# The small operands of attention's two norms, moved from SBUF to a PSUM bank

## What was changed

Mean, variance and the Newton intermediate `s` of both norms lie in a PSUM bank that attention did not use; the guess `g`, the result `y` and the shift `m` stay in SBUF, and so does variance plus eps, which ScalarE reads. The first Newton product becomes (var + eps) x g in one operation, and the second multiplies by g, so that each of VectorE's operations on two tensors has at most one of them in SBUF. Where two are read, the order is s, g instead of g, s.

```diff
-        meanvar = [sb(f"meanvar{j}", [P, TT, 2]) for j in range(2)]
-        lnt = [sb(f"lnt{j}", [P, 6, TT]) for j in range(2)]
+        lnt = [sb(f"lnt{j}", [P, 5, TT]) for j in range(2)]
...
+        norm_bank = bank("norm_bank", [P, 2, 3, TT])
+        meanvar = [norm_bank[:, j, 0:2, :].rearrange("q x t -> q t x") for j in range(2)]
...
-                    pool.tensor_scalar(xn[j][:, t, :], h_sb[:, b % 3, t, :], lnt[j][:, 4, t:t + 1],
-                                       lnt[j][:, 5, t:t + 1], ALU.mult, ALU.add).then_inc(xn_ready[j], 1)
+                    pool.tensor_scalar(xn[j][:, t, :], h_sb[:, b % 3, t, :], lnt[j][:, 3, t:t + 1],
+                                       lnt[j][:, 4, t:t + 1], ALU.mult, ALU.add).then_inc(xn_ready[j], 1)
...
-                v, g, s, y, m = (lnt[j][:, k, :] for k in (0, 2, 3, 4, 5))
+                g, y, m = (lnt[j][:, k, :] for k in range(2, 5))
+                mean, var, s = (norm_bank[:, j, k, :] for k in range(3))
                 wait(dve, guess_ready[j], b, 2, 2)
-                dve.tensor_tensor(s, g, g, ALU.mult).then_inc(newton[j], 1)
+                dve.scalar_tensor_tensor(out=s, in0=var, scalar=EPS, in1=g, op0=ALU.add, op1=ALU.mult).then_inc(newton[j], 1)
                 wait(dve, newton[j], b, 5, 1)
-                dve.tensor_tensor(s, s, v, ALU.mult).then_inc(newton[j], 1)
+                dve.tensor_tensor(s, s, g, ALU.mult).then_inc(newton[j], 1)
                 wait(dve, newton[j], b, 5, 2)
                 dve.tensor_scalar(s, s, -0.5, 1.5, ALU.mult, ALU.add).then_inc(newton[j], 1)
                 wait(dve, newton[j], b, 5, 3)
-                dve.tensor_tensor(y, g, s, ALU.mult).then_inc(newton[j], 1)
+                dve.tensor_tensor(y, s, g, ALU.mult).then_inc(newton[j], 1)
                 wait(dve, newton[j], b, 5, 4)
-                dve.scalar_tensor_tensor(out=m, in0=meanvar[j][:, :, 0], scalar=-1.0, in1=y,
+                dve.scalar_tensor_tensor(out=m, in0=mean, scalar=-1.0, in1=y,
                                          op0=ALU.mult, op1=ALU.mult).then_inc(newton[j], 1)
```

## The computation

```python
def _layernorm(x, axis=-1, eps=1e-05):
    m = jnp.mean(x, axis=axis, keepdims=True)
    v = jnp.var(x, axis=axis, keepdims=True)
    return (x - m) / jnp.sqrt(v + eps)
...
h = _L0_tok_ref(...)
h = h + _L0_attn_ref(_layernorm(h, axis=-1), ...)
h = h + _L0_ffn_ref(_layernorm(h, axis=-1), ...)
```

## Baseline

| | before |
|---|---|
| median of 3 runs (lowest, highest) | 1792.87 us (1788.56, 1793.14) |
| profiled execution: its own time, its span | 1789.97 us, 1788.2 us |
| TensorE matmul busy, whole span | 1654.3 us (93%) |
| VectorE, ScalarE, GpSimd busy, whole span | 812.5, 761.9, 661.1 us |
| TensorE, VectorE, GpSimd busy in 215 to 1040 us (825 us) | 783.0, 517.6, 397.5 us |
| granted TensorE clock in 215 to 1040 us | 0.98 |

### Its profile

How to read it: one execution, slowest core, us unless ns; L and a number is a source line. 1 busy time by engine, 2 the same in 40 slices (tenths; PEclk the granted TensorE clock), 3 DMA queues, 4 the chain that set the end, 5 groups by cost and what they waited for, 6 DMA issues and landing times. The chain is left out here.

```text
span 1788.2 us, 32933 instructions
## 1 busy us (share of the span) xinstructions
PE 1654.3 (93%) x11552; PEld 1431.1 (80%) x11552; DVE 812.5 (45%) x2378; ACT 761.9 (43%) x2054; POOL 661.1 (37%) x895
## 2 busy tenths in 40 slices
PE   1888799999999999999999959999999999999998
PEld 1888688888988888888888847888888888888886
DVE  8995456666555766655666532211111111111111
ACT  5762255555555555455555542323232323232321
POOL 2885344545444544444544439511111111111110
PEclk9999799999999999999999979999999999999999
DMA  1342211222221222221222133210101010101000
GB/s 53 113 145 101 69 45 51 61 65 60 66 57 51 64 63 63 63 59 49 66 63 70 46 116 119 76 65 10 60 14 56 18 52 22 48 23 47 23 23 24
DMA packets 101409, 104.69 MB, mean 59 GB/s; under 512 B 17056, under 2 KB 75296, under 8 KB 101280
## 3 DMA queue, kind: packets, MB, share of 16 engines
q1 hardware_dynamic: 83712, 89.40, 16.2%
q10 hardware_dynamic: 17568, 13.63, 2.6%
HBM read 44.24 MB, written 33.55 MB: 44 GB/s over the span
## 5 line engine op out<-in xcount | busy, mean ns | idle before, releaser
L1150 DVE TENSOR_TENSOR g_lo<-g_raw,g_hi 128x512 fp32r<-128x512 f32 x128 | 100.3, 783 | 543.5 <-ACT g_hi L1142 543.5
L1139 ACT ACTIVATE g_raw<-up_bank,b 128x512 f32<-128x512 f32 x128 | 88.0, 687 | 498.1 <-PE up_bank L1170 498.1
L916 PE MATMUL shared<-xt_hi,whi 128*128 128x256 f32 x896 | 278.8, 311 | 1.8 <-DVE xt_lo L866 1.5
L721 POOL TENSOR_SCALAR probs<-probs,recips 128x128 f32<-128x128 f32 (+1 forms) x512 | 210.1, 424 | 186.6 <-DVE recips L899 186.5
L794 ACT ACTIVATE probs<-probs,neg_max 128x128 f32<-128x128 f32 (+1 forms) x512 | 227.4, 447 | 108.9 <-DVE neg_max L894 108.0
L918 PE MATMUL shared<-xt_hi,wlo 128*128 128x256 f32 x896 | 250.8, 280 | 0.0
L917 PE MATMUL shared<-xt_lo,whi 128*128 128x256 f32 x896 | 250.4, 280 | 0.0
L1168 PE MATMUL up_bank<-x_hi,up_hi 128*128 128x512 f32 x512 | 201.6, 394 | 12.2 <-POOL up_lo L1119 11.4
L1170 PE MATMUL up_bank<-x_hi,up_lo 128*128 128x512 f32 x512 | 202.9, 396 | 0.0
L1180 PE MATMUL out_bank<-down_hi,g_hi 128*128 128x512 f32 x512 | 202.6, 396 | 0.0
L1181 PE MATMUL out_bank<-down_lo,g_hi 128*128 128x512 f32 x512 | 202.5, 396 | 0.0
(11 more groups left out here) (164 smaller groups left out, 3150.1 us busy)
## 6 DMA issues: line engine op xcount, KB each, us to landing
q_t<-q_cos SPq DMA_DIRECT2D x512, 32.0 KB, 1.9
mixed<-ystage SPq DMA_DIRECT2D x32, 256.0 KB, 2.4
q_t<-q_nope SPq DMA_DIRECT2D x256, 32.0 KB, 1.8
h_dram<-h_sb SPq DMA_DIRECT2D x16, 512.0 KB, 2.8
x_dram<-x_t SPq DMA_DIRECT2D x16, 512.0 KB, 3.3
x_raw<-x_dram SPq DMA_DIRECT2D x32, 256.0 KB, 5.7
res<-h_dram SPq DMA_DIRECT2D x8, 1024.0 KB, 5.7
out<-res SPq DMA_DIRECT2D x32, 256.0 KB, 2.1
```

The source lines that it names most:

```text
L721: ins = pool.tensor_scalar(probs[:, n % RING, cols], probs[:, n % RING, cols], recips[:, n, t:t + 1], 1.0, ALU.mult, ALU.mult)
L916: pe.matmul(out, lh, rh, start=first and n == 0, stop=False)
```

## On the chip

New time over old: 0.983, so faster.

The kernel became faster: 1761.74 us (median of 4 runs, 1761.15 to 1762.66) against 1793.01 us (median of 4 runs), a ratio of 0.983 with a 95% interval of 0.981 to 0.985. The profiled execution took 1762.01 us, its span is 1760.2 us (before: 1788.2 us).

A forecast was written before the change was run, and what follows sets the result against it. The prediction took TensorE to bound the kernel where the change acts. From 1792.9 us it took 1 us for small waits for VectorE, giving about 1791.9 us, range 1787 to 1796 us.

The forecast's parts named there:

- almost none of this lies on the path: In attention, TensorE waits for the normalised tile only twice, with Newton operations already short; under 0.5 us in all expected there.
- VectorE's earlier finish would become idle time: In the middle of attention, VectorE's saved time was to go idle; small waits for VectorE were given 1 us.
- the waits that the profile names: TensorE's waits for VectorE between 180 and 1062 us: 1.5 us for xt_lo, 1.1 us left out of the rows.
- the largest wait: TensorE's 39.1 us between 180 and 1062 us, put down to nothing that the profile shows.
- the faster side: The unexplained 39.1 us hangs on VectorE after all; half back gives 1773 us; faster by over 0.3% had chance 0.10.
- VectorE's time given back: Over 30 norms, scaling and product lines at 170 ns each: 30 x (0.454 + 0.221) = 20 us of VectorE time.
- The 1.22 us: A Newton operation on VectorE takes 1.22 us beside a GpSimd operation, 0.17 us when GpSimd rests.

## Looking back

### Why the prediction was wrong

**The cause.** The gain of 31 us (1793.0 to 1761.7 us) is TensorE's: once in each batch but the first it waited 2.44 us for VectorE's copy of head 3's transposed probabilities, and that copy stood on VectorE's queue behind the Newton step of the second norm (the one ahead of the feed-forward), with no gap between. The change took 1.3 us off the step (2.27 to 0.95 us), so 1.3 us off the wait (2.45 to 1.13 us), and with the shorter wait the granted clock stopped falling to 1.2 GHz, which had cost 1.76 us in each of nine batches. With 1.28 us of copies put into the step, operands in PSUM all the same, the kernel took 1797.5 us; with the change for the second norm alone it took 1759.3 us, for the first alone 1789.7 us; with every operand in SBUF but the second norm's step moved behind the copy, 1765.9 us.

**The step that failed: "almost none of this lies on the path".** The prediction held that VectorE's earlier finish would become idle time. It rested on the waits that the profile names, 1.5 and 1.1 us for VectorE. But the largest wait, 39.1 us ahead of the product with V, had no name, and it was taken for none of VectorE's. That product waits for several counters, one of them raised by VectorE's copy; the timeline shows the copy ending 0.06 us before the first weights are loaded, and no gap above 0.04 us on VectorE in the 4 us before. The mean of 624 ns for the scaling also hid where the time went: 13 of the 30 took 1.22 us, every one of them in the second norm, whose step stands ahead of the copy, and the others 0.17 us. The prediction named a wait for VectorE as the faster side (half of the 39.1 us back: 1773 us) and gave it one chance in ten; half of it, 39.1 to 19.2 us, is just what came back.

**A term that was missing: the clock.** Even that alternative counted only the wait. The falls of the granted clock behind it were nine of about 1.76 us, 16 us. With one copy of 128x448 numbers put into the step of the kernel after, the wait was 1.52 us, the clock did not fall in the middle of attention, and the kernel took 1770.5 us, 9 us more; a second copy made the wait 2.18 us, brought ten falls and cost 27 us more.

**What was right.** VectorE's time given back was put at 20 us and is 21.3 us (812.5 to 791.2). A Newton line was expected at the same length from PSUM as from an undisturbed SBUF, within a few tens of ns: 159 to 168 ns after, 160 to 170 before. The 1.22 us was read as a hold by GpSimd, and that stands: beside the same 1.27 us GpSimd operation the line takes 0.17 us from PSUM. The Trainium skill (SBUF — State Buffer, Who interferes with whom) says that a VectorE operation with two SBUF inputs, or a tensor_scalar in a mode that uses both ports, excludes a GpSimd operation reading SBUF, and that the later one blocks for the whole of the other. The trace agrees: the held operations end within 0.02 us of GpSimd's, the two-input product at 438.92 us as well as the one-input scaling at 440.17 us. Which mode the scaling ran in, no run here shows.

**A loss beside the gain.** The change also moved every later SBUF tensor by 48 bytes per partition; the weight loads of the largest matmul group went from 188 to 192 ns. With a spare tensor in the gap they took 188 ns again, and attention 837.0 us instead of 842.1; between the medians, 1759.4 and 1761.7 us, the difference isn't settled.

### What to carry to other kernels

A wait of the bottleneck engine that the profile can't name is not a wait for nothing: read in the code which counters it waits for, and look which engine's instruction ended just before. An engine that is half idle on average can be without a gap just where the bottleneck waits for it, and then a few hundred ns in an operation on two numbers per partition count in full, once per batch. Moving the operation behind the awaited one is the other cure (1765.9 us here, with every operand still in SBUF), as long as its own result isn't then late.

### What the runs showed of the hardware

- A wait of TensorE cost more than its length. With waits of 2.2 to 2.8 us in each batch the granted clock fell to half for 3.4 us at nine or ten of fourteen (the kernel before, the change for the first norm alone, two copies put into the step); in the profiled runs with 1.5 us or less there was no fall between 235 and 1000 us, and one single wait of 1.80 us had one behind it. A fall cost 1.76 us.
- VectorE's tensor_scalar with one SBUF input was held by GpSimd like the two-input product (1.22 us, 168 ns from PSUM), while none of the 256 reciprocals on SBUF, of 2 numbers per partition too, took more than 167 ns in the kernel before, though 35 of them began while a GpSimd operation ran.
- A shift of 48 bytes per partition in SBUF changed the median weight load of the matmuls on xt_lo from 188 to 192 ns and back. Which of the moved tensors does it was not tried.
